# Graph attention on 8 cores: values in parts of eight tiles, high parts by casting transfers, nine mask buffers, other block ends

### Which function is being tuned?

```python
h_prime = (x @ weight.T).reshape(n, 4, 32)            # n = 8192
alpha_src = jnp.sum(h_prime * att_src, axis=-1)
alpha_dst = jnp.sum(h_prime * att_dst, axis=-1)
C = alpha_src[None, :, :] + alpha_dst[:, None, :]
adj_t = adj_matrix.T[..., None]                        # 0 or 1
tau = adj_t * jnp.exp(jnp.maximum(0.2 * C, C))
att_weights = tau / jnp.sum(tau, axis=1, keepdims=True)
z = jnp.einsum('mnh,nhf->mhf', adj_t * att_weights, h_prime)
out = _layernorm(x + z.reshape(n, 128) + bias)
```

### What does the change do?

Sizes of parts, the split of the sign maps, the number of mask buffers and the groups at the end:

```diff
-    NMASK = 7
-    EDGE = [1, 4]
+    NMASK = 9
+    EDGE = [1, 2]
-    CU = CH // UT
-    QC = CH * HP
+    PART_TILES = [4, 4] + [8] * (TILES // 8 - 1) + [8] * (TILES // 8) * (PASSES - 1)
+    PARTS = len(PART_TILES)
...
-    NV = 6
+    NV = 3
+    CAST_FROM = 10
...
-    FIRST_PACK = 12
+    FIRST_PACK = 13
...
-    X_BEFORE_ADJ = 8
+    X_BEFORE_ADJ = 6
+    RES_BEHIND = 4
...
-    GROUPS = [(0, 2), (2, 2), (4, 2), (6, 1), (7, 1)]
-    SCALAR_NORMS = 3
+    GROUPS = [(0, 3), (3, 3), (6, 2)]
+    SCALAR_NORMS = 2
 
     def vector_pairs(k):
         if k < UNITS:
-            return PAIRS[:1] if k > 4 and k % 3 == 1 else PAIRS[:2]
-        return PAIRS[:1] if k % 2 else PAIRS[:2]
+            return PAIRS[:1] if k > 4 and k % 2 else PAIRS[:2]
+        if k < UNITS + 12:
+            return PAIRS[:1]
+        return PAIRS[:2] if k % 5 in (0, 2) else PAIRS[:1]
```

A part is now four, four, and then eight tiles. ScalarE casts the first ten parts; parts 10 to 16 (from unit 36 on) are cast by transfers from GpSimd's queue. The residual's load waits for adjacency unit 4, and adjacency starts two pieces of x earlier:

```diff
+            sp.wait_ge(a_loaded[RES_BEHIND], 16)
             sp.dma_start(x_res[:, :, :], x_own.rearrange("(b p) f -> p b f", p=P)).then_inc(res_loaded, 16)
...
-                elif k % CU == 0 and k // CU + 1 < PASSES * CHUNKS:
-                    high_parts(k // CU + 1)
+                elif k + 3 in PART_UNIT[3:CAST_FROM]:
+                    high_parts(PART_OF[k + 3])
...
             def low_parts(n):
-                dve.wait_ge(hi_ready, n)
...
+                if n < CAST_FROM:
+                    dve.wait_ge(hi_ready, n)
+                else:
+                    dve.wait_ge(hi_cast, 16 * (n - CAST_FROM + 1))
...
             def product(n):
...
+                if n == NF:
+                    dve.wait_ge(first_lo, FIRST // UT)
+                elif n > NF:
+                    dve.wait_ge(lo_ready, n - NF)
...
-                n = (k + 1) // CU
-                if (k + 1) % CU == 0 and n < PASSES * CHUNKS:
+                if k + 1 in PART_UNIT[2:PARTS]:
+                    n = PART_OF[k + 1]
                     low_parts(n)
-                    if n + 1 < PASSES * CHUNKS:
+                    if n + 1 < PARTS:
                         product(n + 1)
...
+            for n in range(CAST_FROM, PARTS):
+                pool.wait_ge(f_ready, n)
+                pool.wait_ge(units_done, PART_UNIT[n - NV + 1])
+                tiles = PART_TILES[n]
+                pool.dma_start(vals[:, n % NV, 0, 0:tiles, :], factors(n, 0, tiles)).then_inc(hi_cast, 16)
```

More of the change, by code:

```diff
@@ L39, in gat_residual_layernorm @@
     HBANKS = 4
-    NMASK = 7
-    EDGE = [1, 4]
+    NMASK = 9
+    EDGE = [1, 2]
     CH = 4
     CHUNKS = TILES // CH
-    CU = CH // UT
-    QC = CH * HP
+    PART_TILES = [4, 4] + [8] * (TILES // 8 - 1) + [8] * (TILES // 8) * (PASSES - 1)
+    PARTS = len(PART_TILES)
+    PART_START = [sum(PART_TILES[:n]) for n in range(PARTS + 1)]
+    PART_UNIT = [t // UT for t in PART_START]
+    PART_OF = [max(n for n in range(PARTS) if PART_UNIT[n] <= k) for k in range(PASSES * (TILES // UT))]
+    WIDE = max(PART_TILES)
+    FIRST = PART_TILES[0]
+    QC = FIRST * HP
     QU = UT * HP
     NF = 2
-    NV = 6
+    NV = 3
+    CAST_FROM = 10
     XLOADS = [512, 512, 1024, 1024, 1024, 1024, 1024, 1024, 512, 512]
@@ L114, in gat_residual_layernorm @@
         raw = hp[:, 0, 0:BLKS * SETS * 2 * PW].rearrange("p (b k c) -> p b k c", b=BLKS, k=SETS)
-        fbuf = sb("fbuf", [P, NF, QC, 2, VW], F32)
-        vals = sb("vals", [P, NV, CH, 2, HALF], F16)
+        fbuf = sb("fbuf", [P, NF, WIDE * HP, 2, VW], F32)
+        vals = sb("vals", [P, NV, 2, WIDE, HALF], F16)
         x_res = sb("x_res", [P, BLKS, FEAT], F32)
@@ L198, in gat_residual_layernorm @@
         hi_ready = sem("hi_ready")
+        hi_cast = sem("hi_cast")
         lo_ready = sem("lo_ready")
@@ L234, in weights_of, with factors @@
                     .to_broadcast([P, own.stop - own.start, HP, VW]))
+        def factors(n, t0, t1):
+            return fbuf[:, n % NF, t0 * HP:t1 * HP, :, :].rearrange("p (t h) k v -> p t (h k v)", t=t1 - t0)
         block = ctx.enter_context(nc.Block())
@@ L325, in await_unit @@
             def await_unit(k):
-                if k < CU:
+                if k < PART_UNIT[1]:
                     pe.wait_ge(first_lo, k + 1)
-                elif k % CU == 0:
-                    pe.wait_ge(lo_ready, k // CU)
+                elif k in PART_UNIT:
+                    pe.wait_ge(lo_ready, PART_OF[k])
                 pe.wait_ge(masks_ready, k + 1)
@@ L334, in products @@
                 m = slice(b * P, (b + 1) * P)
+                n = PART_OF[k]
                 for j in range(UT):
-                    v = vals[:, k // CU % NV, k % CU * UT + j, :, :]
+                    v = vals[:, n % NV, :, (k - PART_UNIT[n]) * UT + j, :]
                     nc.tensor.matmul(ps[:, b, HP * 2 * PW:SETS * 2 * PW].rearrange("p (l h v) -> p l h v", l=2, h=HP),
@@ L411, in high_parts @@
                 if n >= NV:
-                    act.wait_ge(units_done, (n - NV + 1) * CU)
+                    act.wait_ge(units_done, PART_UNIT[n - NV + 1])
                 act.wait_ge(f_ready, n)
-                nc.scalar.copy(vals[:, n % NV, :, 0, :],
-                               fbuf[:, n % NF, :, :, :].rearrange("p (t h) k v -> p t (h k v)", t=CH)).then_inc(hi_ready, 1)
+                tiles = PART_TILES[n]
+                nc.scalar.copy(vals[:, n % NV, 0, 0:tiles, :], factors(n, 0, tiles)).then_inc(hi_ready, 1)
             def signs(k):
@@ L426, in evacuate @@
                 nc.scalar.copy(raw[:, b, :, :], block_sums(b)).then_inc(sums_out, 1)
-            for u in range(CU):
+            for u in range(FIRST // UT):
                 act.wait_ge(first_f, u + 1)
-                nc.scalar.copy(vals[:, 0, u * UT:(u + 1) * UT, 0, :],
-                               fbuf[:, 0, u * QU:(u + 1) * QU, :, :].rearrange("p (t h) k v -> p t (h k v)", t=UT)).then_inc(first_hi, 1)
+                nc.scalar.copy(vals[:, 0, 0, u * UT:(u + 1) * UT, :], factors(0, u * UT, (u + 1) * UT)).then_inc(first_hi, 1)
             copy_target(7, 7)
@@ L450, in _, with scale_group @@
                         evacuate(b)
-            act.wait_ge(first_end, FIRST_ENDS)
[L454 to L463, removed]
-            for e in range(SCALAR_NORMS):
[L465 to L470, removed]
+            def scale_group(e):
+                b0, nb = GROUPS[e]
+                act.wait_ge(nmean_ready, e + 1)
+                for o in range(b0, b0 + nb):
+                    nc.scalar.activation(y[:, o, :], y[:, o, :], ACT.Identity, bias=nmean[:, o:o + 1],
+                                         scale=rstd[:, o:o + 1]).then_inc(y_scaled, 1)
+            act.wait_ge(first_end, FIRST_ENDS)
+            for b0, nb in GROUPS:
+                for b in range(b0, b0 + nb):
+                    act.wait_ge(sums_done, BLKS + b + 1)
+                    nc.scalar.copy(raw[:, b, :, PW:2 * PW], block_sums(b)[:, :, PW:2 * PW]).then_inc(low_out, 1)
+            for e in range(SCALAR_NORMS):
+                scale_group(e)
         @block.vector
@@ L546, in _ @@
                 if c == NEGATED_EARLY:
-                    dve.wait_ge(s_copied, EARLY_UNITS // CU)
+                    dve.wait_ge(s_copied, EARLY_UNITS * UT // CH)
                     negate_s(0, EARLY_UNITS * UT, 0).then_inc(negated, 1)
@@ L598, in first_low_parts @@
                 dve.wait_ge(first_hi, u + 1)
-                nc.vector.tensor_tensor(vals[:, 0, tiles, 1, :],
-                                        fbuf[:, 0, u * QU:(u + 1) * QU, :, :].rearrange("p (t h) k v -> p t (h k v)", t=UT),
-                                        vals[:, 0, tiles, 0, :], ALU.subtract).then_inc(first_lo, 1)
+                nc.vector.tensor_tensor(vals[:, 0, 1, tiles, :], factors(0, u * UT, (u + 1) * UT),
+                                        vals[:, 0, 0, tiles, :], ALU.subtract).then_inc(first_lo, 1)
             first_low_parts(0)
@@ L610, in low_parts @@
             def low_parts(n):
-                dve.wait_ge(hi_ready, n)
-                nc.vector.tensor_tensor(vals[:, n % NV, :, 1, :],
-                                        fbuf[:, n % NF, :, :, :].rearrange("p (t h) k v -> p t (h k v)", t=CH),
-                                        vals[:, n % NV, :, 0, :], ALU.subtract).then_inc(lo_ready, 1)
-            def product(n):
-                q = slice(n * QC, (n + 1) * QC)
-                nc.vector.tensor_tensor(fbuf[:, n % NF, :, :, :], hq[:, q, :].unsqueeze(2).to_broadcast([P, QC, 2, VW]),
-                                        e12[:, q, :].unsqueeze(3).to_broadcast([P, QC, 2, VW]), ALU.mult).then_inc(f_ready, 1)
+                if n < CAST_FROM:
+                    dve.wait_ge(hi_ready, n)
+                else:
+                    dve.wait_ge(hi_cast, 16 * (n - CAST_FROM + 1))
+                tiles = PART_TILES[n]
+                nc.vector.tensor_tensor(vals[:, n % NV, 1, 0:tiles, :], factors(n, 0, tiles),
+                                        vals[:, n % NV, 0, 0:tiles, :], ALU.subtract).then_inc(lo_ready, 1)
+            def product(n):
```

(14 more changed lines are left out.)

### What did one profiled run look like?

How to read it: one execution, slowest core, us unless ns; L and a number is a source line. 1 busy time by engine, 2 the same in 40 slices (tenths; PEclk the granted TensorE clock), 3 DMA queues, 4 the chain that set the end, 5 groups by cost and what they waited for, 6 DMA issues and landing times.

```text
span 250.8 us, 7487 instructions; the slowest of 8 cores (247.1 to 250.8 us)
## 1 busy us (share of the span) xinstructions
PE 219.2 (87%) x3301; PEld 207.2 (83%) x3301; DVE 221.3 (88%) x372; ACT 202.3 (81%) x256; POOL 24.6 (10%) x50
## 2 busy tenths in 40 slices
PE   7899598997999999989989998898999999937930
PEld 7588368897999998989989897897999999927930
DVE  3489879999999998989989799999999999943884
ACT  2589548797999999879889999998899999991330
POOL 2009739100000000000000000000000000000121
PEclk9999979999999999999999999999999999995985
DMA  6999999999999999999910000000000000000011
GB/s 143 251 316 111 75 78 82 82 82 83 83 79 88 83 83 90 81 85 86 83 17 3 4 3 0 3 3 1 3 3 3 3 0 3 3 0 3 11 37 39
DMA packets 8656, 14.31 MB, mean 57 GB/s; under 512 B 944, under 2 KB 3248, under 8 KB 8624
## 3 DMA queue, kind: packets, MB, share of 16 engines
q0 software_dynamic: 4608, 8.39, 43.0%
q1 hardware_dynamic: 3872, 5.31, 7.7%
q10 hardware_dynamic: 144, 0.13, 0.2%
HBM read 38.47 MB, written 0.52 MB: 156 GB/s over the span
## 4 chain that ended last, share of the span: by engine, by line
DVE 47%; ACT 24%; issue 10%; DMA 8%; PE 6%; SPq 2%; another core or an unknown queue 1%; POOL 0%; POOLq 0%; DVEq 0%; ACTq 0%
ACT mask L375 19%; DVE mask L509 16%; DVE mask L520 15%; DVE vals L612 5%; DMA x_all<-in_xT 5%; DVE fbuf L618 4%; DMA adj_low<-in_adj 3%; PE ps L341 3%; ACT vals L414 2%; SPq L242 2%; PE ps L274 2%; PE ps L337 2%; ACT hp L426 1%; DVE hp L639 1%
## 5 line engine op out<-in xcount | busy, mean ns | idle before, releaser
L341 PE MATMUL ps<-vals,mask 128*128 128x132 f16 x2048 | 187.3, 221 | 0.0
L375 ACT ACTIVATE mask<-d_bc,s_all 128x1024 fp8e4<-128x1024 f32 x153 | 163.9, 1146 | 0.0
L341 PEld LDWEIGHTS ps<-vals,mask 128*128 128x128 fp8e4 x2048 | 160.7, 96 | 0.0
L337 PE MATMUL ps<-vals,x_all 128*128 128x132 f16 x512 | 93.8, 224 | 8.2 <-DVE mask L520 8.0
L337 PE MATMUL ps<-vals,adj_low 128*128 128x132 f16 x512 | 91.7, 221 | 7.3 <-DVE mask L520 7.1
L509 DVE TENSOR_SCALAR mask<-d_bc,neg_s 128x1024 fp8e4<-128x1024 f32 x103 | 74.5, 756 | 0.0
L337 PEld LDWEIGHTS ps<-vals,x_all 128*128 128x128 fp8e4 x512 | 49.6, 97 | 10.1 <-DVE mask L520 6.8
L337 PEld LDWEIGHTS ps<-vals,adj_low 128*128 128x128 fp8e4 x512 | 48.7, 95 | 9.9 <-DVE mask L520 6.6
L520 DVE SCALAR_TENSOR_TENSOR mask<-mask,x_all 128x1024 int32<-128x1024 int32 x32 | 39.4, 1230 | 7.0 <-ACT mask L375 3.5
L520 DVE SCALAR_TENSOR_TENSOR mask<-mask,adj_low 128x1024 int32<-128x1024 int32 x32 | 39.3, 1228 | 2.5 <-ACT mask L375 1.7
L414 ACT CAST vals<-fbuf 128x528 f16<-128x528 f32 x31 | 19.6, 631 | 14.8 <-DVE fbuf L618 14.8
(11 more groups left out here) (87 smaller groups left out, 73.5 us busy)
## 6 DMA issues: line engine op xcount, KB each, us to landing
adj_low<-in_adj POOLq DMA_DIRECT2D x16, 256.0 KB, 28.4
x_all<-in_adj POOLq DMA_DIRECT2D x16, 256.0 KB, 66.8
x_all<-in_xT SPq DMA_DIRECT2D x6, 512.0 KB, 10.9
x_all<-in_xT SPq DMA_DIRECT2D x4, 256.0 KB, 8.4
x_res<-in_x_own SPq DMA_DIRECT2D x1, 512.0 KB, 14.4
out<-y SPq DMA_DIRECT2D x3, 128.0 KB, 1.8
w_in<-in_weights ACTq DMA_DIRECT2D x1, 128.0 KB, 3.4
out<-y SPq DMA_DIRECT2D x2, 64.0 KB, 1.5
```

The costliest lines, as they stand in the source:

```text
L337: nc.tensor.matmul(ps[:, b, HP * 2 * PW:SETS * 2 * PW].rearrange("p (l h v) -> p l h v", l=2, h=HP), adj_unit(u)[:, j, m], v.rearrange("p ...
L341: last = nc.tensor.matmul(ps[:, b, h * 2 * PW:(h + 1) * 2 * PW].rearrange("p (l w) -> p l w", l=2), mask8[:, k % NMASK, h, j, m], v[:, :, ...
L375: return nc.scalar.activation(mask8[:, k % NMASK, h, j, :], d_bc[:, i * HP + h, :], ACT.Sign, bias=s_all[:, at:at + 1], saturate=False)
```

### How fast was the old version?

| what | us |
|---|---|
| median of 2 timed runs | 251.34 (251.16 to 251.52) |
| profiled execution, its own time | 252.95 |
| its span on the slowest core | 250.8 (the cores: 247.1 to 250.8) |
| PE busy | 219.2 (87%) |
| DVE (VectorE) busy | 221.3 (88%) |
| ACT (ScalarE) busy | 202.3 (81%) |
| POOL (GpSimd) busy | 24.6 (10%) |
| chain that ended last | DVE 47%, ACT 24%, issue 10%, DMA 8%, PE 6% |

### What did the forecast say?

Three engines share the bound: adjacency DMA in the first pass, nearly gapless ScalarE in the second, with TensorE nearly binding. Gains 0.5 + 2 + 2 + 5 = 9.5 us, less 1 for waits and a clock dip, gave 242.8 us, range 239 to 248.

### Did it help?

Slower: a run takes 2.9% more time than it did.

The changed kernel takes 259.21 us (median of 11 runs, 258.01 to 269.26) against 251.7 us (median of 10) of the kernel before: the ratio is 1.0291, with an interval of 1.026 to 1.0322. It is slower by 2.9%, where 242.8 us had been forecast. The profiled execution took 259.49 us; its cores span 254.8 to 257.8 us, where those of the profiled execution before span 247.1 to 250.8.

The account below looks back on a forecast made before the run.

Parts of the forecast that it names:

- Beginning adjacency earlier shifts bytes in a full queue: First pass, adjacency loads: starting them earlier cannot end that stream much sooner; given 0.5 us.
- First pass, forecast 2.5 us less: First pass: 0.5 us from earlier adjacency, 2 us from ScalarE reaching its evacuation in time, its casts following products by more units.
- Second pass, forecast 2 us less: Second pass: ScalarE, nearly gapless, saves 2 us; TensorE at 84.6 us nearly binds; VectorE loses 7 of 45 compares.
- the sum: Second pass, ScalarE: 82 signs and no cast take 86.4 us instead of 88.6 for 75 signs and 14 casts.
- Block ends, forecast 5 us less: After the last mask: two edge units instead of four, three groups instead of five; 18.7 us against 23.8, 5 us less.
- The other side's story, casting transfers that stall TensorE: Casting transfers or their GpSimd issue land late, stall TensorE 2 us at each of seven parts; about 256 us; slower 0.04.

### Why was the prediction wrong?

It forecast 242.8 us and a gain of 8.5 us; measured were 259.2 us, 7.5 us above the kernel before (ratio 1.0291).

**Main cause, missing from the prediction: the residual.** The change lets SyncE load the residual only behind adjacency unit 4, and VectorE still adds the bias to it at unit 7. On the slowest core the load went out at 40.7 us, took 32.8 us, and VectorE, whose next instruction started only behind it, stood 21.2 us at an addition whose result is first read at 180.5 us; TensorE and ScalarE stood behind it. With the wait taken out and all else of the change kept, the cores with a granted clock of 0.92 or more took 239.6 to 240.7 us (medians of two jobs), 5.2 to 6.1 below the kernel before; with the wait kept and the addition moved to unit 20, 239.1 to 239.3 us, 6.6 below. With the wait alone added to the kernel before, they went from 245.9 to 262.6 us. Three edits show the same cause from three sides. The times of the runs in which they were measured say the same in kind, with a smaller gain where the wait was taken out: 253.3 to 255.1 us against 256.0 to 256.3 of the kernel before, 249.6 to 249.9 with the addition at unit 20, and 276.6 with the wait alone.

**The step that failed** was "Beginning adjacency earlier shifts bytes in a full queue": it weighed the changed order of the loads as bandwidth only, put 0.5 us to it, gave the residual's new wait no term at all, and asked of no transfer when it would land against who waits for it. In place of 0.5 us gained, the new order cost a wait of 18.1 to 21.2 us on the eight cores. The trace of the kernel before had the rows that tell it (DMA issues with KB and median us to landing; the addition and its start):

```profile
adj_low<-in_adj POOLq DMA_DIRECT2D x16, 256.0 KB, 28.4
L686 DVE TENSOR_TENSOR x_res<-x_res,bias_bc x1: 1229/1229/1229, 55.4 to 55.4; 128x1024 f32<-128x1024 f32 x1
```

VectorE reaches that addition at 55.4 us, the DMA share is 1.03 from 60 to 90 us, and an adjacency transfer of 256 KB in the first half takes a median of 28.4 us from issue to landing. A 512 KB load issued after unit 4 had landed, near 40 us in the changed kernel, could hardly be there by 55. As to adjacency itself the step held: its first transfer went out near 17 us instead of 19, and the stream ended near 127 us in both kernels (start of the last issue plus the longest landing, medians of eight cores).

**Why the load took 32.8 us.** Issued at 8.1 to 8.9 us, ahead of the adjacency, it took 12.3 to 26.9 us on the 24 cores of three profiles; issued behind unit 4 it took 30.7 to 33.8 us on the 32 cores of four, and half of it 19.0 to 20.2 us. All 16 adjacency transfers of the first half and nearly all of the second (33.3 to 41.7 us) had been issued by GpSimd before it, yet it landed at 73.5 us, long before the last of them: it shares, it does not queue behind all. The Trainium skill's page "DMA: Bandwidth & Descriptors", section "Queues, rings and completion order", says that each DMA engine goes round-robin between the queue rows that have work, packet by packet; the landing amid the stream and its growth with size agree with that, but no run here shows the packets' order.

**How much of the stall stayed.** Net it cost about 13 us: the changed kernel lies 7.2 us above the kernel before by its cores' medians (255.1 against 247.9), and some 6 below without the stall. So of a stall of 19 us (median of the eight cores) some 6 came back. It is probably the time that adjacency would have taken anyway, because it went on landing during the stall: with the bias added late VectorE waited 5.1 to 6.8 us for adjacency on the four cores with a clock of 0.97 or more, and behind the stall it waited for adjacency on none of the eight cores, while on the slowest of them all three engines were busy 35.00 of 35 us (90 to 125 us). In the kernel before, where VectorE waits only 0 to 3.4 us for adjacency, 16.7 us of a stall of 17.3 to 19.0 stayed. The split is put together from two jobs and not isolated by a run.

**First pass, forecast 2.5 us less (0.5 for adjacency, 2 for an earlier evacuation): not there.** Without the stall the whole gain is 5.2 to 6.6 us, and the stages behind the evacuation give 6.6 of it by the cores' medians, so the first pass ended no earlier, if not up to 1 us later. ScalarE's part of it came true: before, on all eight cores, it began the evacuation 2.0 to 2.2 us after TensorE had closed block 0 of the first pass; with the bias added late, on the same four cores, it began 0.2 us after, having waited 0.3 to 2.3 us for TensorE. But block 0 closed no earlier: the last mask of the first pass was packed at 127.2 to 131.3 us before, and at 128.6 to 129.3 us with the bias added late. What was won was spent in waiting for adjacency, 5.1 to 6.8 us instead of 0 to 3.4. The forecast had named the adjacency stream as a bound of this pass and then let ScalarE's gain through it.

**Second pass, forecast 2 us less: right in sign, 3.3 us measured, and by another way than the sum says.** 82 signs took 85.4 us, 1.04 us each (1.05 forecast), with no gap and no cast between them. Before, ScalarE needed 88.6 us for 75 signs and 14 casts, and 2.7 us of that were waits for VectorE's products ahead of four of the casts (waited for: us in total, times, longest; 137 to 226 us):

```profile
ACT vals L414 <- DVE fbuf L618: 2.7, 4, 0.9
```

So 14 casts of 0.53 us (7.4) were traded for 7 signs of 1.04 us (7.3), which is worth next to nothing, and most of the gain is those waits, which the sum held without naming them.

**Block ends, forecast 5 us less: 3.8 measured on the slowest core, 3.3 by the medians.** The end took 20.0 us from the last packed mask instead of 18.7, because the first group started 4.0 us after the mask and not 2.9. TensorE was busy 14.00 of 14 us around that mask (230 to 244 us) and closed block 0 only 2.0 us after it, where the blocks then closed 0.7 us apart: it came to the last two units about 1.3 us late, with earlier ones still to do; that had been left out. The chain of the groups itself was close to the forecast: 4.1 and 4.1 us for the first two (4.1 and 4.2 forecast), and 7.8 us from the start of the third to the end (7.5).

**The other side's story, casting transfers that stall TensorE: not seen.** The seven transfers landed 2.9 us after issue (median, at most 3.9 on any core), GpSimd spent 0.53 us on each, and VectorE never waited for one.

### What carries over to other kernels?

When a load is moved behind others, write down two times, when it will land in the traffic that it now meets and when the first engine asks for it. Here the end of the adjacency stream hardly moved; what cost the time was one landing of 32.8 us against one early request, and everything behind that request in VectorE's order stood too. An operation on late data belongs as late in the order as its result allows: here moving one addition by 13 units undid the loss. And when an engine is about to be relieved, ask what it will wait for next: on ScalarE 2 us were freed at the end of the first pass, and the wait for adjacency took them. A three-slice hole in all compute rows over a full DMA row is read in one step, from the longest wait on one instruction that runs once.

### What did the runs show of the hardware that was not expected?

- A load of 512 KB issued amid casting transfers that hold the DMA share at 1.03 took 30.7 to 33.8 us (32 cores of four profiles), and half of it 19.0 to 20.2 us, against 12.3 to 26.9 us where it was issued ahead of them, at 8.1 to 8.9 us.
- During the hole TensorE's granted clock went from 1.00 to 0.50 (1.2 GHz, the lower of its two levels) and was still there in 76 to 80 us, with 16 matmuls in 1.64 us, 103 ns each, against 58 ns (606 in 35 us) at 1.00 from 90 us on. In the kernel before the same level stood in 227 to 230 us, after TensorE had been busy 1.65 us of 7; with two edge units it was busy throughout and kept 1.00 between 230 and 244 us.
- Casting transfers from one place on the chip to another, 264 KB written each, landed in 2.9 us (median) beside a VectorE that was busy nearly throughout.
